# The last tile of a gated state-space block with a ternary feed-forward: order of its last matmuls and issue of its stores

## What was changed

In the last tile alone, `project` runs three blocks behind `hidden` instead of two. The first projection, not `from_product`, opens the banks of y and holds the wait for y of the tile before; `from_product` comes after the projection of block 5 and before those of blocks 6 and 7. The last projection's first half signals a semaphore of its own, and ScalarE's scaling of that half waits for it instead of for the whole projection. Of the eight stores of the last tile SyncE issues four (partition groups 0 and 1) and ScalarE four (groups 2 and 3).

```diff
+        def store_last(eng, j, groups):
+            ts = slice(j * TB // 2, (j + 1) * TB // 2)
+            for b in groups:
+                eng.dma_start(out_b[NT - 1, b][:, ts, :], obuf[32 * b:32 * b + 32, (NT - 1) % 2, ts, :]
+                              ).then_inc(stored[(NT - 1) % 2], 16)
...
             for j in range(2):
                 sp.wait_ge(added, 2 * NT - 1 + j)
-                ts = slice(j * TB // 2, (j + 1) * TB // 2)
-                for b in range(4):
-                    sp.dma_start(out_b[NT - 1, b][:, ts, :], obuf[32 * b:32 * b + 32, (NT - 1) % 2, ts, :]
-                                 ).then_inc(stored[(NT - 1) % 2], 16)
+                store_last(sp, j, range(2))
...
             def y_scaled(i, g):
-                act.wait_ge(q_used, at(i, H, H))
+                if is_tile(i, NT - 1) and g == 0:
+                    act.wait_ge(y_first_half, 1)
+                else:
+                    act.wait_ge(q_used, at(i, H, H))
...
             for g in range(KD):
                 y_scaled(NT - 1, g)
+            for j in range(2):
+                act.wait_ge(added, 2 * NT - 1 + j)
+                store_last(act, j, range(2, 4))
...
             def from_product(i):
+                last = is_tile(i, NT - 1)
                 pe.wait_ge(tl_done, at(i, 1, 1))
                 for g in range(KD):
-                    pe.wait_ge(y_done, at(i, KD, g + 1 - KD))
+                    if not last:
+                        pe.wait_ge(y_done, at(i, KD, g + 1 - KD))
                     split3(y_bank[g][:, :], [(wfrom_h[:, g * P:(g + 1) * P], wfrom_l[:, g * P:(g + 1) * P],
-                                              t_h[:, :], t_l[:, :])], True, False)
+                                              t_h[:, :], t_l[:, :])], not last, False)
...
             def project(i, h):
                 pe.wait_ge(ql_done, at(i, H, h + 1))
+                opens = is_tile(i, NT - 1) and h == 0
                 for g in range(KD):
+                    if opens:
+                        pe.wait_ge(y_done, at(i, KD, g + 1 - KD))
                     for m in (q_h, q_l):
                         ins = pe.matmul(y_bank[g][:, :], tern2[:, h, g * P:(g + 1) * P], m[:, h % QR, :],
-                                        start=False, stop=(h == H - 1 and m is q_l))
+                                        start=(opens and m is q_h), stop=(h == H - 1 and m is q_l))
+                    if is_tile(i, NT - 1) and h == H - 1 and g == 0:
+                        ins.then_inc(y_first_half, 1)
                 ins.then_inc(q_used, 1)
...
-                    if h == LAG:
+                    if h == LAG and not last:
                         from_product(i)
-                    if h >= LAG:
+                    if last and h == LAG:
+                        continue
+                    if last and h > LAG:
+                        project(i, h - LAG - 1)
+                    elif h >= LAG:
                         project(i, h - LAG)
...
             run_tiles(tile_steps)
+            project(NT - 1, H - LAG - 1)
+            from_product(NT - 1)
             for h in range(H - LAG, H):
                 project(NT - 1, h)
```

More of the change, by code:

```diff
@@ L256, in build @@
         y_done = sem("y_done")
+        y_first_half = sem("y_first_half")
         yblk_done = sem("yblk_done")
```

## The computation

```python
def ffn(x):
    h = _bitlinear(x, w_fc) + gate * (x @ v.T @ fast_b.T @ u.T)
    r = jnp.maximum(h, 0.0)
    return _bitlinear(r * r, w_proj)            # 256 -> 1024 -> 256
def attn(x):                                    # 256 -> 128 -> 256
    ...
    _, s_seq = jax.lax.scan(step, s0, (lam, u_in))    # s = l * s + u
    t_tilde = t + jnp.einsum('btr,rp->btp', s_seq, C_mat)
    return jnp.einsum('btp,pd->btd', t_tilde, W_fromP)
xn = _layernorm(x)
return x + attn(xn) + ffn(xn)
```

## Where the time went without the edit

| what | value |
|---|---|
| median of 3 runs | 778.91 us (778.88 to 779.27) |
| profiled execution, own time | 781.22 us |
| its span in the profile | 779.2 us |
| TensorE busy | 748.9 us, 96% |
| VectorE busy | 625.0 us, 80% |
| ScalarE busy | 600.0 us, 77% |
| share of the chain that ended last: TensorE | 94% |
| relu of one block on ScalarE (line 504), mean | 683 ns |
| square of one block on ScalarE (line 510), mean | 633 ns |
| high part of one block on ScalarE (line 513), mean | 615 ns |
| low part of one block on VectorE (line 699), mean | 691 ns |

### Profiler output for the unedited kernel

How to read it: one execution, slowest core, us unless ns; L and a number is a source line. 1 busy time by engine, 2 the same in 40 slices (tenths; PEclk the granted TensorE clock), 3 DMA queues, 4 the chain that set the end, 5 groups by cost and what they waited for, 6 DMA issues and landing times.

```text
span 779.2 us, 11672 instructions
## 1 busy us (share of the span) xinstructions
PE 748.9 (96%) x3296; PEld 617.8 (79%) x3296; DVE 625.0 (80%) x1133; ACT 600.0 (77%) x1032; POOL 236.7 (30%) x721
## 2 busy tenths in 40 slices
PE   2979999999999999999999999999999999999995
PEld 1768888888888888888888888888888888888873
DVE  4778888888888888888888888888888878888663
ACT  3648878777887887788788778877877887787774
POOL 4252223333322333332233333222333312233000
PEclk9999999999999999999999999999999999999998
DMA  9403554444455444445554444555444455543311
GB/s 222 94 27 82 135 136 113 104 109 104 114 135 135 106 112 111 105 111 135 136 123 94 114 105 107 135 136 125 92 117 107 106 132 135 129 89 90 80 31 43
DMA packets 199599, 86.04 MB, mean 110 GB/s; under 512 B 142432, under 2 KB 191216, under 8 KB 199536
## 3 DMA queue, kind: packets, MB, share of 16 engines
q1 hardware_dynamic: 197616, 84.77, 45.3%
q10 hardware_dynamic: 1920, 0.54, 0.4%
HBM read 52.77 MB, written 32.51 MB: 109 GB/s over the span
## 4 chain that ended last, share of the span: by engine, by line
PE 94%; issue 2%; DVE 1%; POOL 1%; ACT 1%; DVEq 0%; SPq 0%; ACTq 0%
PE bank L922 29%; PE bank L915 29%; PE bank L853 23%; PE bank L916 7%; PE bank L898 1%; PE bank L897 1%; PE bank L888 1%; PE bank L887 1%; PE bank L937 1%; PE bank L972 0%; PE bank L867 0%; DVE sign L754 0%; ACT r_buf L504 0%; DVE stats L616 0%; DVE xn L636 0%
## 5 line engine op out<-in xcount | busy, mean ns | idle before, releaser
L504 ACT ACTIVATE r_buf<-bank,s 128x512 f32<-128x512 f32 x256 | 174.7, 683 | 110.2 <-PE bank L916 109.4
L699 DVE TENSOR_TENSOR q_l<-q_buf,q_h 128x512 fp32r<-128x512 f32 x256 | 174.3, 691 | 69.1 <-ACT q_h L513 65.7
L922 PE MATMUL bank<-q_h,tern 128*128 128x512 f32 x512 | 199.3, 389 | 1.0 <-DVE q_l L699 1.0
L915 PE MATMUL bank<-xT_h,tern 128*128 128x512 f32 x512 | 199.4, 389 | 0.3 <-ACT low_st L561 0.3
L922 PE MATMUL bank<-q_l,tern 128*128 128x512 f32 x512 | 199.2, 389 | 0.0
L915 PE MATMUL bank<-xT_l,tern 128*128 128x512 f32 x512 | 199.2, 389 | 0.0
L510 ACT ACTIVATE q_buf<-r_buf 128x512 f32<-128x512 f32 x256 | 162.0, 633 | 8.1
L409 POOL TENSOR_TENSOR mean<-stats 128x4 f32<-128x4 f32 x32 | 7.0, 218 | 415.2 <-DVE stats L616 408.6
L922 PEld LDWEIGHTS bank<-q_h,tern 128*128 128x128 f32 x512 | 96.1, 188 | 21.4 <-DVE q_l L699 1.4
L915 PEld LDWEIGHTS bank<-xT_h,tern 128*128 128x128 f32 x512 | 96.1, 188 | 20.7 <-ACT low_st L561 0.8
L915 PEld LDWEIGHTS bank<-xT_l,tern 128*128 128x128 f32 x512 | 96.1, 188 | 19.9
(11 more groups left out here) (140 smaller groups left out, 1192.7 us busy)
## 6 DMA issues: line engine op xcount, KB each, us to landing
xbuf<-L_attn_x SPq DMA_DIRECT2D x128, 128.0 KB, 4.1
xres<-L_attn_x SPq DMA_DIRECT2D x128, 128.0 KB, 2.9
out<-obuf SPq DMA_DIRECT2D x124, 128.0 KB, 2.8
turned<-xblk SPq DMA_DIRECT2D x120, 128.0 KB, 2.5
xT<-turned SPq DMA_DIRECT2D x30, 512.0 KB, 4.5
wfc_nat<-L_ffn_w_fc SPq DMA_DIRECT2D x1, 1024.0 KB, 10.2
wpj_nat<-L_ffn_w_proj SPq DMA_DIRECT2D x4, 256.0 KB, 9.3
wu_nat<-L_attn_W_U SPq DMA_DIRECT2D x1, 512.0 KB, 6.9
```

Of the source, the lines that this page charges most:

```text
L504: act.activation(r_buf[:, h % 2, :], p_bank[h % 2][:, :], ACT.Relu, scale=s1[:, h:h + 1]).then_inc(r_done, 1)
L699: dve.tensor_tensor(q_l[:, h % QR, :], q_buf[:, h % QR, :], q_h[:, h % QR, :], ALU.subtract).then_inc(ql_done, 1)
L915: pe.matmul(dst, tern1[:, kd, cols], m[:, k % 2, kd, :], start=(kd == 0 and m is xT_h), stop=False)
L922: ins = pe.matmul(y_bank[g][:, :], tern2[:, h, g * P:(g + 1) * P], m[:, h % QR, :], start=False, stop=(h == H - 1 and m is q_l))
```

## Expected

In the last tile, TensorE's stream and then the tail behind it were taken to set the end. Savings of 1.84 + 0.45 + 1.93 = 4.2 us gave 778.91 - 4.2 = 774.7 us, range 773.8 to 776.2 us.

## Measured

The edit hardly moved the run time (-0.49%).

| | kernel before | with the change |
|---|---|---|
| runs timed side by side | 18 | 18 |
| median | 780.97 us | 777.33 us |
| lowest to highest | 778.73 to 782.05 us | 774.21 to 778.35 us |
| profiled execution, own time | 781.22 us | 777.91 us |
| its span | 779.2 us | 776.1 us |

The ratio is 0.9951, with a 95% interval of 0.9941 to 0.9961: on 778.91 us that is 3.8 us less, between 3.0 and 4.6 us.

A forecast was written before the change was run, and what follows sets the result against it.

The forecast's parts named there:

- Both stops of TensorE go: Last tile: TensorE's waits ahead of the W_fromP product (0.59 us) and the last projection (0.95 us) were expected to disappear.
- They are worth 1.84 us: Last tile, TensorE: saving from removing both stops and the slow restart, 0.59 + 0.95 + 0.30 = 1.84 us.
- a slow restart: Last projection on TensorE: takes 1.21 us where one in a full stream takes 0.91 us; 0.30 us expected to go.
- The half signal: Tail of the last tile: the first scaling starts half a projection earlier, saving about 0.45 us.
- The split stores save half of the issue: Last eight stores: 3.86 us of issue on SyncE halves over two queues, saving 1.93 us before a final 1.9 us landing.
- ScalarE's stores might land as late as its loads at the start: Strongest way to slower: landing 9.7 us instead of 1.9 us, ending at about 782.5 us; slower by over 0.2% had chance 0.02.
- The time is 778.91 - 4.2 = 774.7 us: Whole kernel: the summed saving of 4.2 us taken off a base of 778.91 us, with a range of 773.8 to 776.2 us.

## Review

### Why the prediction was right in kind and wrong in its time

The measured outcome, a kernel faster by 0.49% (ratio 0.9951, 0.9941 to 0.9961), comes from the last tile alone, in three parts that experiments isolated: the new order of the matmuls 2.1 us, the halved wait of the first scaling 0.47 us, the split stores 1.2 us, together 3.8 us. The order is the main cause: with the old order put back, both stops of TensorE returned (0.59 us ahead of the W_fromP product, 0.95 us ahead of the last projection), and the way from a fixed mark in the last tile (ScalarE's `t_h`) to the first scaling took 21.17 us instead of 19.04 us.

- *Both stops of TensorE go, as the product and two projections now lie behind the last hidden block, ahead of the last projection.* Right: neither stop is in the trace after. VectorE had the low part of the last block done 1.2 us before TensorE wanted it (766.13 + 0.69 against 768.00 us). The later product and the later projections were only put back together, so how much each does alone isn't shown.
- *They are worth 1.84 us.* Too small; they are worth 2.13 us. The sum took the idle time that the rows print, 0.59 + 0.95 us, and 0.30 us for a slow restart. But a matmul's record is 0.39 us long while matmuls in a full stream start 0.227 us apart, so each record reaches 0.16 us into the next one's place and a stop hides that much. From start to start the two stops cost 754.69 - 753.71 - 0.23 = 0.75 us and 769.32 - 767.98 - 0.23 = 1.11 us in the kernel before, 1.86 us together. Slow restarts make most of the rest, about 0.12 us after each stop: the four matmuls of the last projection started within 770.12 - 769.32 = 0.80 us, where three spacings are 0.68 us. The other 0.16 us or so of the 0.30 us were the length of the last record, not a restart.
- *The half signal, by which the first scaling waits for half of the last projection only, is worth 0.45 us.* Right: without it the first scaling, and all behind it, came 0.47 us later.
- *The split stores save half of the issue, 1.93 us, with the landing unchanged at 1.9 us.* This term was too large. The issue was halved (from 3.86 us to 1.90 us), but from its end to the end of the span it now takes 2.66 us where it took 1.91 us. One queue kept the DMA engines at 0.55 of their time and 129 GB/s; two fill them, at 202 to 227 GB/s. With half of the bytes in the same eight stores the time from first issue to end fell from 4.57 us to 3.78 us. So of 1.93 us, 1.2 us came.
  On this the Trainium skill says, in "DMA: Bandwidth & Descriptors", section "Issuing engines are not separate DMA queues", that transfers issued by several engines run on the same 16 DMA engines and interleave, so that issuing from more engines saves only the time of issue. The trace agrees: the busy share went from 0.55 to over 1.0 and no further.
- *ScalarE's stores might land as late as its loads at the start, 9.7 us.* They landed after 2.4 us. The loads too ran while the DMA engines were full (a share of 1.11 to 1.14 from 5 to 20 us in the kernel before); what made them so much later isn't shown.
- *The time is 778.91 - 4.2 = 774.7 us, at most 776.2 us.* This is the step that failed. The gain was 4.2 us in the forecast and 3.8 us in the runs, within its interval; the time was 777.33 us, because 778.91 us was not the level of the kernel before: its median over 18 runs is 780.97 us. Its three first runs all lay at the lower of two levels, while of its 18 runs in all 7 lay at 778.7 to 779.3 us, those three among them, and 11 at 780.7 to 782.1 us. The runs with the change split likewise, four at 774.2 to 775.0 us, thirteen at 776.9 to 778.4 us and one at 776.2 us; level against level the medians differ by 3.9 us (778.93 and 775.0) and 3.7 us (781.27 and 777.6). The profiled execution, from whose trace every term of the sum was read, had taken 781.22 us, the upper level; the prediction did not use that number. From there the sum would have ended at 777.0 us. The 4.2 us came so near to 3.8 us partly by luck: the stops were taken 0.29 us too low and the split 0.73 us too high.
- *Where the levels come from* was outside the prediction. In the start-up TensorE runs its matmuls 0.43 us apart (1.2 GHz by the spacing, though the granted clock reads 1.00 there) and goes over to 0.23 us at about 25 us in some executions and about 34 us in others; from the second tile on the executions agree to 0.2 us. With TensorE kept busy through the start-up by 50 small transposes all four runs lay at 773.97 to 774.37 us; with 30, three lay at 774.1 to 774.5 us, and the fourth, at 777.07 us, had the long spacing again, at a granted clock of 0.50. What makes a single execution go over early or late isn't shown.
  The Trainium skill, in "TensorE: Matmul & The Clock Gate", section "Wait — 56ns, not 53.3ns?", gives 426.7 ns from start to start for 512 columns at 1.2 GHz, and 215.7 ns at 2.4 GHz. The traces agree on the first (0.427 us) and show 0.227 us for the second.

### What to carry to other kernels

Before taking a base time from a few runs, look at whether the profiled execution agrees with them: if it is 2 us off in a kernel whose gain is to be 4 us, there may be two levels, and the forecast of a time needs both. Read a stop of TensorE from start to start of its matmuls, not from the idle time printed, and price a second issuing queue by the busy share of the DMA engines: at 0.55 on one queue there is less than a factor of two to be had. At the end of this kernel the removed stops and the earlier scaling counted in full (2.1 and 0.47 us), so work that doesn't depend on the last block, such as a product into the same bank, belongs in front of the last block's consumer.

### What the runs showed of the hardware

- Stores from SBUF with 256-byte rows (64 values of 4 bytes) ran at 202 to 227 GB/s with the DMA engines full, and at 129 GB/s when a single queue issued them, eight of 64 KB in 3.86 us.
- In the start-up TensorE's matmuls kept the long spacing from about 22 us to about 34 us without a stop in four of the six profiled executions without added transposes. The granted clock in the view of stretches read 1.00 there; in the run with 30 transposes added to the start-up it read 0.50 at the same spacing. Here the spacing told the level and the printed clock did not.
- The run with 30 transposes lost the short spacing about 1.4 us after the end of a pause of 2.22 us, and had it back only at about 33 us.
